# Window attention and depthwise convolution: merged softmax operations, split QK and value operands, padding in two pieces

**Trace summary.** One profiled execution on the slowest core, in us unless ns is written; L12 is line 12 of the kernel. 1 busy time (PEld: TensorE's weight loads), 2 busy tenths in 40 slices (PEclk: granted clock), 3 DMA queues, 4 the chain that ended last, 5 costly groups with the idle time before them and its releaser, 6 DMA issues. The chain is left out here.

```text
span 1056.1 us, 37484 instructions; the slowest of 8 cores (1046.8 to 1056.1 us)
## 1 busy us (share of the span) xinstructions
PE 914.1 (87%) x15696; PEld 714.5 (68%) x15696; DVE 836.4 (79%) x1800; ACT 729.7 (69%) x1467; POOL 691.6 (65%) x943
## 2 busy tenths in 40 slices
PE   1899999999989999899998999799998999796281
PEld 1677777877667777677776777677776777575241
DVE  3366665699877899689986999779986899788787
ACT  0576665678767888578775888578875788675442
POOL 0644444667675778677766777667776777775753
PEclk9999999999998999899998999899998999898586
DMA  7400003000300013000300003000000000000111
GB/s 196 131 3 2 3 2 94 3 14 23 118 26 16 26 40 105 18 16 27 117 27 16 18 26 118 19 24 27 26 26 16 18 27 27 18 25 25 44 44 70
DMA packets 18168, 42.77 MB, mean 40 GB/s; under 512 B 2896, under 2 KB 15440, under 8 KB 17104
## 3 DMA queue, kind: packets, MB, share of 16 engines
q1 hardware_dynamic: 16400, 39.00, 11.3%
q10 hardware_dynamic: 1600, 1.37, 0.6%
HBM read 20.64 MB, written 19.73 MB: 38 GB/s over the span
## 5 line engine op out<-in xcount | busy, mean ns | idle before, releaser
L894 POOL TENSOR_TENSOR yt<-yt,prod 128x448 f32<-128x448 f32 (+1 forms) x240 | 253.3, 1055 | 205.0 <-ACT prod L747 185.7
L1190 DVE SCALAR_TENSOR_TENSOR psC<-x1m,weff,psC 128x392 f32<-128x392 f32 (+1 forms) x434 | 273.0, 629 | 10.8 <-ACT psC L723 8.1
L865 POOL TENSOR_TENSOR sT<-sT,mx 128x392 f32<-128x392 f32 x192 | 160.3, 844 | 81.4 <-DVE mx L1078 78.4
L693 ACT ACTIVATE P<-sT 128x392 f32<-128x392 f32 x192 | 102.8, 536 | 124.6 <-POOL sT L865 124.4
L391 PE MATMUL psR<-xn,wm 128*128 128x400 f32 x384 | 172.3, 531 | 8.5 <-ACT nt L647 3.6
L872 POOL TENSOR_TENSOR P<-P,rc 128x392 f32<-128x392 f32 x192 | 160.7, 851 | 19.3 <-DVE rc L1092 19.3
L1071 DVE TENSOR_TENSOR sT<-psS,BM 128x392 f32<-128x392 f32 x192 | 107.4, 560 | 61.9 <-PE psS L412 59.4
L468 PE MATMUL psO<-PT,V 49*32 49x49 f32 x6144 | 110.1, 210 | 50.1 <-ACT PT L703 49.0
L468 PEld LDWEIGHTS psO<-PT,V 49*32 49x32 f32 x6144 | 83.0, 109 | 95.7 <-ACT PT L703 65.9
L747 ACT ACTIVATE prod<-x1t,weff 128x448 f32<-128x448 f32 (+1 forms) x240 | 139.1, 631 | 3.3 <-POOL yt L894 2.6
L391 PE MATMUL psR<-wm,xn 128*128 128x192 f32 x512 | 137.6, 351 | 0.4 <-ACT kt L675 0.4
(11 more groups left out here) (112 smaller groups left out, 1852.8 us busy)
## 6 DMA issues: line engine op xcount, KB each, us to landing
Xm<-in_x SPq DMA_DIRECT2D x7, 1568.0 KB, 8.5
out<-ym SPq DMA_DIRECT2D x55, 196.0 KB, 1.9
Xt<-in_x SPq DMA_DIRECT2D x16, 392.0 KB, 10.7
out<-yt SPq DMA_DIRECT2D x23, 224.0 KB, 2.1
Xm<-in_x SPq DMA_DIRECT2D x2, 784.0 KB, 11.4
out<-ym SPq DMA_DIRECT2D x7, 224.0 KB, 1.9
out<-yt SPq DMA_DIRECT2D x7, 140.0 KB, 1.8
out<-Xm SPq DMA_DIRECT2D x2, 224.0 KB, 2.2
```

Of the source, the lines that this page charges most:

```text
L865: TT(v, v, per_window(mx[:, u, :]), ALU.subtract).then_inc(centred, 1)
L894: TT(acc, acc, product(q, i), ALU.add).then_inc(conv_p, 1)
L1190: v_.scalar_tensor_tensor(out=out, in0=v, scalar=weff[:, n % 2, 0, tap:tap + 1], in1=acc, op0=ALU.mult, op1=ALU.add).then_inc(conv_m, 1)
```

**Old kernel.**

| what | before |
| --- | --- |
| median of 3 runs | 1059.71 us (1057.87 to 1079.25) |
| profiled execution, its time and span | 1058.13 us, 1056.1 us |
| TensorE busy, its weight loads | 914.1 us (87%), 714.5 us (68%) |
| VectorE / ScalarE / GpSimd busy | 836.4 / 729.7 / 691.6 us |
| mean granted clock of the slowest core | 0.941 of full speed |
| ScalarE exponential waiting for GpSimd's subtraction | 124.4 us, 6.3 us at the longest |
| GpSimd waiting for ScalarE's products | 185.7 us |
| one image end: weights and padding on GpSimd | 551.29 to 556.87 us |

**Task.**

```python
# B, H, W, C = 64, 56, 56, 192; windows of 7x7 shifted by 3; 6 heads of 32
x = x + window_attention(groupnorm(x))      # layer 0
x = x + depthwise_conv3x3(groupnorm(x))     # layer 1

def window_attention(x):
    xw = windows(roll(x, -3))               # 64 windows of 49 tokens per image
    q, k, v = heads(xw @ qkv_w + qkv_b)
    attn = softmax(q @ k.T / sqrt(32) + bias + mask)
    return roll(unwindow((attn @ v) @ proj_w + proj_b), 3)
```

**Change tried.** The three units of the softmax become one operation each for the bias addition, the maxima, the sums and the reciprocals, over 1176 elements; the subtractions, exponentials and multiplications stay in units. VectorE's and ScalarE's orders in a slot change. The normalised main channels are written to `nm`, copied to float32r (`xmh`) on ScalarE, and the rest (`xml`) is subtracted on GpSimd; the QK and value products are five float32r passes instead of two plain fp32 passes (one fp32 product counts as two instructions) and two float32r ones. The projection keeps its plain fp32 main channels. Padding is cut in two pieces and both lie one slot later; GpSimd adds the second half of the products in the same slot.

```diff
+            def split5(out, wc, rhs_h, rhs_l, rhs_t, w_first):
+                terms = ((wmh[:, wc], rhs_h), (wmh[:, wc], rhs_l), (wml[:, wc], rhs_h),
+                         (wth[:, wc], rhs_t), (wtl[:, wc], rhs_t))
+                if not w_first:
+                    terms = (terms[0], terms[2], terms[1], terms[3], terms[4])
+                for i, (w, v) in enumerate(terms):
+                    a, b = (w, v) if w_first else (v, w)
+                    last = mm(out, a, b, start=(i == 0), stop=(i == 4))
+                return last
...
-                mixed(psR[:, place(n, r, j), 0:WIN * WN], slice(128 * j, 128 * j + 128), even(xn[:, r % 2, :]),
+                split5(psR[:, place(n, r, j), 0:WIN * WN], slice(128 * j, 128 * j + 128), even(xmh[:, r % 2, :]), even(xml[:, r % 2, :]),
                       even(xts[:, r % 2, :]), True).then_inc(qk_done, 1)
...
             # ScalarE, one slot
                     normalise(*m, 0)
+                    split(*m, 0)
                     normalise(*m, 1)
-                if live(*s):
-                    exponentials(*s, 0)
-                if live(*m):
-                    split(*m)
+                    split(*m, 1)
+                if tail:
+                    products(*c, c[1] % 2 * 2 + 0)
                 if live(*b):
                     evacuate_qk(*b, 0)
                 if live(*o):
                     evacuate_pt(*o, 0)
                 if live(*s):
-                    exponentials(*s, 1)
+                    exponentials(*s, 0)
                 if live(*b):
                     evacuate_qk(*b, 1)
+                if live(*s):
+                    exponentials(*s, 1)
                 if live(*o):
                     evacuate_pt(*o, 1)
...
                 if tail:
-                    products(*c, c[1] % 2 * 2 + 0)
+                    products(*c, c[1] % 2 * 2 + 1)
                 if live(*b):
                     evacuate_v(*b, 0)
...
-                if tail:
-                    products(*c, c[1] % 2 * 2 + 1)
...
             # GpSimd, one slot
                     centre(*s, 0)
                     centre(*s, 1)
-                if streamed(*c1, 2 * TAIL_DRAIN):
-                    add_products(*c1, c1[1] % 2 * 2 + 1)
-                if live(*s):
                     centre(*s, 2)
-                    normalise(*s, 0)
                 if tail:
                     add_products(*c, c[1] % 2 * 2 + 0)
+                if closes(*e3):
+                    pads(e3[0], 0)
                 if live(*s):
+                    normalise(*s, 0)
                     normalise(*s, 1)
                     normalise(*s, 2)
                 if live(*m):
-                    if live(*s):
-                        pool.wait_ge(probs, upto(3, gidx(*s), 3))
+                    low(*m)
                     low_tail(*m)
...
                 if closes(*e2):
                     conv_weights(e2[0])
-                    pads(e2[0])
+                if closes(*e3):
+                    pads(e3[0], 1)
+                if tail:
+                    add_products(*c, c[1] % 2 * 2 + 1)
...
+            def low(n, r):
...
+                pool.wait_ge(high, upto(2, g, 1))
+                TT(tok(xml[:, r % 2, :]), wt(nm[:, r % 2, :]), tok(xmh[:, r % 2, :].bitcast(f32)), ALU.subtract).then_inc(low_m, 1)
...
             # VectorE
+            def add_bias(n, r):
...
+                dve.wait_ge(s_done, upto(3, g, 3))
+                dve.wait_ge(centred, upto(3, g - 1, 3))
+                dve.wait_ge(exped, upto(3, g - 1, 3))
...
+                v_.tensor_tensor(sT[:, :, :], psS[:, :, 0:TOK], BM[:, int(r == STRIPS - 1), :, :],
                                  ALU.add).then_inc(biased, 1)
+            def maxima(n, r):
...
+                v_.reduce_max(mx[:, :, :].rearrange("p u w -> p (u w)"), sT[:, :, :].rearrange("p u (w j) -> p (u w) j", j=L),
+                              AX.X).then_inc(maxed, 1)
...
             # VectorE, one slot: the new order
+                    add_bias(*s)
+                    maxima(*s)
                 if live(*e):
                     residual(*e, 0)
+                    residual(*e, 1)
...
                 if conv:
                     convolve(*c, 1)
+                    convolve(*c, 2)
+                    convolve(*c, 3)
                 if live(*e):
+                    x1_statistics(*e)
+                if closes(*e):
+                    norm_gather(1, e[0])
                 if conv:
                     convolve(*c, 4)
                 if live(*s):
+                    sums(*s)
                 if conv:
                     convolve(*c, 5)
                 if live(*s):
+                    reciprocals(*s)
                 if conv:
                     convolve(*c, 6)
```

More of the change, by code:

```diff
@@ L77, in swin_conv_kernel @@
         XN = WIN * WP
-        xn = sb("xn", [128, 2, XN])
+        nm = sb("nm", [128, 2, TOK])
+        xmh = sb("xmh", [128, 2, XN], f32r)
+        xml = sb("xml", [128, 2, XN], f32r)
         nt = sb("nt", [TAIL, 2, TOK])
@@ L112, in swin_conv_kernel @@
         wm = sb("wm", [128, NW + CH + TAIL])
+        wmh = sb("wmh", [128, NW], f32r)
+        wml = sb("wml", [128, NW], f32r)
         wth = sb("wth", [128, NW + CH + TAIL], f32r)
@@ L181, in swin_conv_kernel @@
         high = sem("high")
+        low_m = sem("low_m")
         low_t = sem("low_t")
@@ L418, in scores @@
                 pe.wait_ge(qk_out, upto(4, g, 4))
-                pe.wait_ge(biased, upto(3, g - 1, 3))
+                pe.wait_ge(biased, upto(1, g - 1, 1))
                 pe.wait_ge(pt_out, upto(3, g - 2, 3))
@@ L446, in transpose_probs @@
                 pe.wait_ge(probs, upto(3, g, u + 1))
-                pe.wait_ge(biased, upto(3, g + 1, u + 1))
+                pe.wait_ge(biased, upto(1, g + 1, 1))
                 for pair in range(PAIRS):
@@ L475, in qk @@
                 if j == 0:
-                    pe.wait_ge(normed, upto(2, g, 1))
+                    pe.wait_ge(low_m, upto(1, g, 1))
                     pe.wait_ge(low_t, upto(1, g, 1))
@@ L499, in values @@
                     p = 2 * i + pr
-                    last = mixed(psR[:, place(n, r, 3 + i), pr * CH:pr * CH + CH], slice(2 * CH, 3 * CH),
-                                 windows(xn[:, r % 2, :], p), windows(xts[:, r % 2, :], p), False)
+                    last = split5(psR[:, place(n, r, 3 + i), pr * CH:pr * CH + CH], slice(2 * CH, 3 * CH),
+                                 windows(xmh[:, r % 2, :], p), windows(xml[:, r % 2, :], p), windows(xts[:, r % 2, :], p), False)
                 last.then_inc(v_done, 1)
@@ L537, in slot @@
                 if (n, r) == (0, 0):
-                    pe.wait_ge(w_low, 1)
+                    pe.wait_ge(w_low, 2)
                     pe.wait_ge(pool_ready, 1)
@@ L618, in split_weights @@
                 act.wait_ge(consts, 16 * CONSTS)
+                A(wmh[:, :], wm[:, 0:NW], ACT.Copy).then_inc(w_high, 1)
                 A(wth[:, :], wf, ACT.Copy).then_inc(w_high, 1)
@@ L638, in normalise @@
                 if tl == 0:
-                    act.wait_ge(v_done, upto(2, g - 2, 2))
-                    A(tok(xn[:, r % 2, :]), wt(xmain(n, r)), ACT.Identity, scale=rs[:, 0, n % 2, 0:1],
+                    act.wait_ge(low_m, upto(1, g - 2, 1))
+                    A(wt(nm[:, r % 2, :]), wt(xmain(n, r)), ACT.Identity, scale=rs[:, 0, n % 2, 0:1],
                       bias=nb1[:, n % 2, 0:1]).then_inc(normed, 1)
@@ L648, in normalise, with split @@
                   bias=nb1[p0:p0 + 64, n % 2, 1:2]).then_inc(normed, 1)
-            def split(n, r):
+            def split(n, r, tl):
                 g = gidx(n, r)
-                act.wait_ge(normed, upto(2, g, 2))
-                act.wait_ge(v_done, upto(2, g - 2, 2))
+                act.wait_ge(normed, upto(2, g, tl + 1))
+                if tl == 0:
+                    act.wait_ge(v_done, upto(2, g - 2, 2))
+                    A(tok(xmh[:, r % 2, :]), wt(nm[:, r % 2, :]), ACT.Copy).then_inc(high, 1)
+                    return
                 A(tok(xts[0:64, r % 2, :]), wt(nt[:, r % 2, :]), ACT.Copy).then_inc(high, 1)
@@ L827, in _ @@
             TT = nc.gpsimd.tensor_tensor
-            for buf in (xn[:, :, :], xts[:, :, :].bitcast(f32)):
+            for buf in (b[:, :, :].bitcast(f32) for b in (xmh, xml, xts)):
                 spare = buf.rearrange("p b (w t) -> p (b w) t", t=WP)[:, :, L:WP]
@@ L849, in tables @@
                 last.then_inc(bias_table, 1)
-                pool.wait_ge(w_low, 1)
+                pool.wait_ge(w_low, 2)
                 pool.wait_ge(folded, 1)
@@ L861, in centre @@
                 g = gidx(n, r)
-                pool.wait_ge(maxed, upto(3, g, u + 1))
+                pool.wait_ge(maxed, upto(1, g, 1))
                 v = sT[:, u, :].rearrange("p (w j) -> p w j", j=L)
@@ L868, in normalise @@
                 g = gidx(n, r)
-                pool.wait_ge(recip, upto(3, g, u + 1))
+                pool.wait_ge(recip, upto(1, g, 1))
```

(77 more changed lines are left out.)

**Effect.** Faster: a run takes 0.94% less time than it did.

| | before | changed |
| --- | --- | --- |
| median | 1069.48 us (4 runs, lowest 1057.87) | 1048.45 us (4 runs, 1047.93 to 1050.58) |
| ratio | 1 | 0.9906, 95% interval 0.9879 to 0.9934 |
| span of the profiled execution | 1056.1 us | 1046.1 us |
| VectorE / ScalarE / GpSimd busy | 836.4 / 729.7 / 691.6 us | 808.6 / 770.1 / 748.4 us |
| TensorE busy, granted clock of the profiled core | 914.1 us, 0.941 | 905.7 us, 0.923 |

The ratio leaves disturbed runs out, the median of before doesn't. The change is 0.9% faster, about 10 us; 20 us were forecast, and the measured time lies inside the forecast range.

What follows compares the result with a forecast made beforehand. TensorE and VectorE were taken to bound the strips together. A net 0.5 us per strip over 64 strips, about 32 us, less 12 us lost at image ends: 1060 - 32 + 12 = 1040 us, range 1000 to 1082.

Steps and rivals of the forecast that it cites:

- Merged operations: VectorE, per strip: three 560 ns bias additions become one; nine large operations and three reciprocals merged, 0.6 us saved.
- still fit under 12 us: Per strip, ScalarE gains a copy (about 0.5 us), GpSimd a subtraction (like that of 950 ns); both stay under 12 us.
- 0.2 to 0.6 us per strip: TensorE: five split passes save 0.05 to 0.2 us per QK product, three products per strip; little for the values.
- Image ends: Padding one slot later makes ScalarE wait at the first convolution tap, TensorE behind it: about 1.5 us more per image.
- the 12 us: Total loss forecast at the image ends, from about 1.5 us more per image.
- The way to the other side: Serial softmax chain sets strips at about 12.8 us, image ends lose 2 us more: about 1085 us; slower by over 2%: 0.24.
- the 12.5 us per strip: Time a strip was taken to need in the undisturbed stretch before the change.

**Why the prediction was right in direction and wrong in size.**

The main cause of the outcome: the change is two things that work against each other. Merged operations, slot orders and padding alone, with QK and the values multiplied from plain fp32 as before, took 1027.6 us, a ratio of 0.9715 to the kernel before (30 us faster); the split operands give 20 us of that back, and 0.9906 is left.

- **The step that failed: that the split's helpers cost nothing, since ScalarE and GpSimd "still fit under 12 us".** They do fit by busy time; GpSimd even waits 139.3 us for the reciprocal. But with plain products and both helpers' work kept the kernel took 1054.1 us (0.9945), with the copy and two columns of the subtraction 1042.5 us (0.9843), with the subtraction and two columns of the copy 1050.6 us (0.9923), with neither 1027.6 us (0.9715). Their price, 24 us together, is paid where an engine waits for the end of theirs. The larger part is at the image's end: the first convolution tap waits 5.34 us for GpSimd's last padding write instead of 3.93 us, the copy lies behind that tap on ScalarE, and TensorE, which waits for ScalarE there, pauses 5.32 instead of 3.17 us (4.80 us with plain products and both helpers' work). Over the whole kernel its waits of this kind are 44.4 us with the split and 24.5 us without. The smaller part is where the second normalisation's sums are gathered: in five of eight images a two-element addition on VectorE takes 1.07 to 1.10 us instead of 0.16 us. In the image looked at it ends with a GpSimd operation (0.02 us after it), TensorE's pause after that grows from 0.21 to 1.50 us, and the next stretch runs at a mean granted clock of 0.63 instead of 1.00.
- **Merged operations: right in kind, 0.43 us per strip and not 0.6.** VectorE's busy time fell by 27.8 us (836.4 to 808.6), 0.43 us for each of 64 strips. With the four operations in three units again the kernel took 1060.8 us (1.0032), so the merging is worth 13 us.
- **TensorE: near the low end of the 0.2 to 0.6 us per strip, and of little use.** A QK product shrank from 1.05 to 0.94 us, strips that TensorE sets from 13.53 to 13.27 us. The two quiet strips behind an image's end are set by VectorE, 13.08 and 13.10 us with split and 13.07 us each with plain operands, so there TensorE's gain is worth nothing. With both helpers at work in either kernel, the five passes instead of plain products were worth 4 us (0.9906 against 0.9945, with intervals that overlap). With two of the five passes left out the time fell to 1027.1 us, about 8 us of it in the first image, which has no convolution, and on average under 1 us in each of the next six.
- **Image ends: the stall moved as forecast, the 12 us were not paid.** ScalarE's first tap waits for the padding at seven ends, 35.8 us in all, and the first image's end now has a strip of 21.47 us that it didn't have. Elsewhere the two strips at the end got shorter, 36.58 to 35.10 us in the sixth image, and the strip behind them too (14.94 to 13.08 us): before, ScalarE waited 17.8 us in all for GpSimd's input normalisation, now 3.8 us. That wait is only a part of it: with the padding put back, whole and one slot earlier, it was 16.3 us again and the strip took 13.74 us. That kernel took 1050.8 us in all (0.9926, interval 0.9902 to 0.9950): no difference that can be told.
- **The way to the other side, a serial softmax loop through GpSimd, did not come.** VectorE is busy 12.68 of 13.08 us in a quiet strip, and GpSimd is the one that waits. Its 1085 us, from strips of 12.8 instead of 12.5 us and 2 us more per image end, was added up wrongly as well: 64 times 0.3 and eight times 2 us are 35 us, so 1095. And the 12.5 us per strip that it and the 12 us limit start from was too short: in the stretch that the prediction read, strips took 12.98 to 13.74 us.

That the sum missed by only 10 us is luck in part: 12 us at the image ends were counted and not paid, against 20 us that the split cost, where a gain had been counted.

What stays open: by subtraction about 17 of the 30 us without the split are neither the merging nor, as far as its run tells, the padding, which leaves the new order of the slots; no run had that alone, and the subtraction takes the parts to add up. The traces show where most of the 30 us lie: the three strips at an image's end took 49.8 us before and 46.0 us with the whole change but the split (means over eight cores and six images).

**What to carry to other kernels.**

Busy time that fits under the strip's length does not make work free: ask at the few places where an engine's end is waited for (an image's end, a gather of sums) what comes later by it, and what the pause then does to TensorE's clock. A precision split that saves one engine some passes has to pay for its copy and its subtraction on others; time the change without it before the two are put together. Merging operations pays on the engine that sets the strip: a quiet strip behind an image's end fell from 13.51 to 13.08 us by it, while a strip that TensorE sets stayed as long as it was (13.28 and 13.27 us).

**What the runs showed of the hardware that was not expected.**

A two-element VectorE addition with both inputs in SBUF, the on-chip memory, took 0.738 us in the mean of the changed kernel's eight (1.07 to 1.10 us in five, 0.16 us in three), 0.160 us with plain operands, and in the strip looked at it ended 0.02 us after the GpSimd operation that ran beside it. The Trainium skill, "SBUF — State Buffer", section "Who interferes with whom", says that a VectorE instruction with two SBUF inputs contends with a GpSimd instruction that reads SBUF, and that the port pair which the two engines share is locked exclusively; the traces agree (1.09 us beside the GpSimd operation, 0.16 us once it had ended).

Less work on TensorE went with a lower mean granted clock: 0.921 to 0.930 on the cores with five passes, 0.875 to 0.889 with three, as TensorE then paused longer for ScalarE (82.6 against 44.3 us in all). And the two instructions of a 400-column fp32 product and two split passes take 1.05 us, five split passes 0.94 us, so the fp32 pair costs little more than three split passes.
